# A first expert stage that runs on lists of tokens, and a causal mask of the last attention added by TensorE

**Profile.** The page is one execution under the profiler, slowest core; times in us unless marked ns, Lnnn a source line. Parts: engine busy times, 40 slices in busy tenths (PEclk is TensorE's granted clock), DMA queues, the critical chain, the costliest instruction groups (busy, mean ns, idle before and its releaser), DMA issues. The chain is left out here.

```text
span 4418.6 us, 98145 instructions
## 1 busy us (share of the span) xinstructions
PE 3746.2 (85%) x38180; PEld 2049.0 (46%) x38180; DVE 3217.2 (73%) x4905; ACT 2715.3 (61%) x5216; POOL 615.0 (14%) x1602
## 2 busy tenths in 40 slices
PE   3659999999999979999957698999999975889337
PEld 2434444444444448888845233333333323555236
DVE  6569999999999955555565798899999968554414
ACT  3538888878888853333336487788888872443135
POOL 3001111111111100000000000000000000443254
PEclk9879999999999979999979799999999987995568
DMA  4863333333323210000029524423323214110113
GB/s 156 266 171 59 59 57 53 63 55 54 64 51 65 53 59 1 0 0 0 0 67 273 123 56 87 93 48 61 57 51 60 48 41 130 41 41 28 73 26 95
DMA packets 309636, 307.82 MB, mean 70 GB/s; under 512 B 34854, under 2 KB 248810, under 8 KB 308328
## 3 DMA queue, kind: packets, MB, share of 16 engines
q1 hardware_dynamic: 305128, 298.43, 29.4%
q0 software_dynamic: 4096, 3.74, 0.3%
HBM read 181.09 MB, written 124.56 MB: 69 GB/s over the span
## 5 line engine op out<-in xcount | busy, mean ns | idle before, releaser
L863 ACT ACTIVATE arenaA<-psum 128x512 f32<-128x512 f32 (+2 forms) x3840 | 2031.1, 580 | 628.1 <-PE psum L766 393.8
L887 DVE TENSOR_REDUCE mp<-psum 128x2 f32<-128x802 f32 x2048 | 1967.0, 991 | 201.3 <-PE psum L718 152.9
L718 PE MATMUL psum<-kst,arenaA 48*128 48x401 bf16 x4096 | 1012.8, 345 | 135.8 <-DVE mp L887 74.9
L766 PE MATMUL psum<-arenaA,kst 51*128 51x256 bf16 (+1 forms) x6656 | 1069.5, 274 | 17.0 <-DMA arenaA<-mrow 15.5
L807 PE MATMUL psum<-arenaA,arenaB 128*32 128x256 f32 x13312 | 1069.1, 393 | 2.4 <-ACT osb L871 2.3
L766 PEld LDWEIGHTS psum<-arenaA,kst 51*128 51x128 bf16 (+1 forms) x6656 | 404.9, 97 | 652.6 <-ACT arenaA L863 550.3
L718 PEld LDWEIGHTS psum<-kst,arenaA 48*128 48x128 bf16 x4096 | 310.2, 94 | 338.4 <-DVE mp L887 229.0
L807 PEld LDWEIGHTS psum<-arenaA,arenaB 128*32 128x32 f32 x13312 | 262.8, 108 | 339.2 <-issue 172.3
L1327 ACT ACTIVATE arenaB<-psum,stat 128x512 f32<-128x512 f32 x256 | 175.9, 687 | 358.7 <-PE psum L1282 358.7
L1398 DVE SCALAR_TENSOR_TENSOR arenaB<-psum,stat,arenaB 128x512 f32<-128x512 f32 x256 | 191.5, 748 | 281.2 <-ACT arenaB L1327 272.4
L891 DVE TENSOR_REDUCE mps<-psum 128x6 f32<-128x768 f32 x256 | 245.3, 959 | 129.7 <-PE psum L729 127.6
(11 more groups left out here) (219 smaller groups left out, 4289.1 us busy)
## 6 DMA issues: line engine op xcount, KB each, us to landing
kx_d<-arenaB SPq DMA_DIRECT2D x96, 400.2 KB
kst<-kx_d SPq DMA_DIRECT2D x256, 150.1 KB
kst<-kx_d SPq DMA_DIRECT2D x256, 100.1 KB
vx_d<-arenaB SPq DMA_DIRECT2D x32, 768.0 KB
arenaB<-vx_d SPq DMA_DIRECT2D x32, 768.0 KB
arenaB<-in_ctxT SPq DMA_DIRECT2D x32, 400.2 KB, 5.3
kst<-kx_d SPq DMA_DIRECT2D x256, 50.0 KB
qs_d<-arenaB SPq DMA_DIRECT2D x48, 256.0 KB, 3.4
```

The lines of the kernel that those rows point to most:

```text
L718: return pe.matmul(psum[:, bank, 0:SC], qst[rows, g, hp, qt * P:(qt + 1) * P], kst[rows, g, hp, k0:k0 + SC], start=True, stop=True)
L766: last = pe.matmul(ps[:, hp, :], kst[rows, g, hp, t * P:t * P + m], qst[rows, g, hp, :], start=True, stop=True)
L863: act.activation(p_ring[0:m, grp % 4, 2 * e:2 * e + 2, 0:n], psum[0:m, t_bank(c, q, u, e), 0:2 * n].rearrange("p (j q) -> p j q", j=2), AC ...
L887: dve.tensor_reduce(mp[:, par, qt, hp:hp + 3:2, quarter], psum[:, bk:bk + 2, 0:SC], AX.X, ALU.max, negate=True).then_inc(s.s_free, 1)
```

**Starting point.**

- median of 3 runs: 4411.38 us (4376.97 to 4412.38)
- the profiled execution: 4420.33 us, its span 4418.6 us
- TensorE matmul (PE) busy: 3746.2 us, 85%
- VectorE (DVE) busy: 3217.2 us, 73%
- ScalarE (ACT) busy: 2715.3 us, 61%
- GpSimd (POOL) busy: 615.0 us, 14%
- mean granted TensorE clock: 0.913

**Reference program.**

```python
# first expert layer: x is normalised, E=8 experts, K=2, D=128, F=512
probs = jax.nn.softmax(jnp.einsum('bsd,ed->bse', x, router_w), axis=-1)
token_probs, probs_idx = jax.lax.top_k(probs, K)
gates = jnp.sum(token_probs[..., None] * jax.nn.one_hot(probs_idx, E, dtype=x.dtype), axis=-2)
def body(acc, params):
    w1w, w1b, w2w, w2b, wgw, wgb, g = params
    y = jax.nn.gelu(jnp.einsum('bsd,fd->bsf', x, wgw) + wgb, approximate=False)
    h = y * (jnp.einsum('bsd,fd->bsf', x, w1w) + w1b)
    out = jnp.einsum('bsf,df->bsd', h, w2w) + w2b
    return (acc + out * g[..., None], None)

# last attention: 16 heads of 8 channels, T=256
scores = jnp.einsum('bqhd,bkhd->bhqk', q, k) / math.sqrt(hd)
scores = jnp.where(causal, scores, -1000000000.0)
probs = jax.nn.softmax(scores, axis=-1)
attn = jnp.einsum('bhqk,bkhd->bqhd', probs, v).reshape(Bb, Tt, d) @ Wproj
```

**Patch.** The dense stage b goes. Its place takes a stage on lists as in e, with lists of up to 4096 rows for each expert, since this layer drops no token. A table made by VectorE names, for each of 23 blocks of 512 rows, the expert and the first row; every engine reads the expert's number into a register at each block, and the weights of that expert are split anew for each block. The lists' memory is filled with rows that point nowhere during the first attention, in ten DMAs. In the last attention the causal mask is added to the transposed scores by two small matmuls for each pair of heads, and GpSimd's select after the exponential goes.

```diff
         mask_qk = sb("mask_qk", [P, 2, P], BF16)
+        mask_kq = sb("mask_kq", [P, 2, P], BF16)
...
+        xb_d = scratch("xb_d", [E * TOK + 512, RW], F32)
...
                     if not c.cross:
+                        for h in range(2):
+                            pe.matmul(ps[:, hp, 0:P], sel64[half64, h, :], mask_kq[half64, h, :], start=False, stop=False,
+                                      skip_group_check=True)
                         last = pe.matmul(ps[:, hp, :], pick[half64, hp, e, :], mrow[half64, g % 2, own * P:T],
                                          start=False, stop=(hp == 1), skip_group_check=True)
                 else:
...
-                if own is None:
+                if own is None or not c.cross:
                     pe.wait_ge(s.p_ready, q * c.NT + 2 * u + 2)
                 else:
...
-                if c.self_ and not c.cross:
-                    mask(q, 0)
                 if q + 1 < NQ4:
                     if q:
                         pool.wait_ge(s.pv_done, q * c.NG)
                     copies(q + 1)
-                if c.self_:
-                    if c.cross:
-                        mask(q, 0)
+                if c.self_ and c.cross:
+                    mask(q, 0)
                     mask(q, 1)
+
+        FILLS = 10
 
...
+                if c.name == "a" and q % 5 == 4 and q < 5 * FILLS:
+                    n = slice(26 * (q // 5), 26 * (q // 5) + 26)
+                    sp.dma_start(xb_d.rearrange("(p n) w -> p n w", p=P)[:, n],
+                                 fill[:, :].unsqueeze(1).to_broadcast([P, 26, RW])).then_inc(filled_b, 16)
...
-        def ffn_pe(pe, c):
-            s = c.ff
-
...
-            def up(m, bank, ch, k, done):
-                r = ch % 2
-                pe.matmul(psum[:, bank, :], wh[:, k, m, :], xl[:, r, :], start=True, stop=False)
-                pe.matmul(psum[:, bank, :], wl[:, k, m, :], xh[:, r, :], start=False, stop=False)
-                pe.matmul(psum[:, bank, :], wh[:, k, m, :], xh[:, r, :], start=False, stop=True).then_inc(done, 1)
...
+            if c.capacity:
+                link(dve.tensor_scalar(r_a, r_c, float(CAP), FAR, ALU.is_gt, ALU.mult))
+            else:
+                link(tt(t_n, src[:, TILES - 1, :], tot[:, TILES - 1, :], ALU.add))
+            link(dve.scalar_tensor_tensor(r_c, rank[:, :, :], -float(c.region), r_c, ALU.mult, ALU.add))
+            if c.capacity:
+                link(tt(r_c, r_c, r_a, ALU.add))
             for one, place, j in ((r_1, r_p1, 0), (r_2, r_p2, 1)):
                 link(tt(r_b, one, r_c, ALU.mult))
                 link(dve.tensor_reduce(place, r_b, AX.X, ALU.add))
-                dve.tensor_scalar(slot_of[:, j, :], place, float(E * CAP - 1), None, ALU.add).then_inc(s.placed, 1)
+                dve.tensor_scalar(slot_of[:, j, :], place, float(E * c.region - 1), None, ALU.add).then_inc(s.placed, 1)
             link(tt(r_1, r_1, L, ALU.mult))
             link(dve.tensor_reduce(r_g1, r_1, AX.X, ALU.add))
             dve.tensor_copy(xr[:, :, C + 2], r_g1).then_inc(s.placed, 1)
             link(tt(r_2, r_2, L, ALU.mult))
             link(dve.tensor_reduce(r_g2, r_2, AX.X, ALU.add))
             dve.tensor_tensor(xr[:, :, C + 3], r_g2, r_g1, ALU.subtract).then_inc(s.placed, 1)
...
+            if not c.capacity:
+                pack_table(dve, link)
...
-            pool.wait_ge(filled, 32)
+            pool.wait_ge(c.filled, c.fills)
             for t in range(TILES):
                 for j in range(2):
-                    pool.indirect_dma_start(xe_d, bass.IndirectOffsetOnAxis(slot_of[:, j, t:t + 1], 0), xr[:, t, :], None,
-                                            bounds_check=E * CAP - 1, oob_is_err=False).then_inc(s.sent, 16)
+                    pool.indirect_dma_start(c.lists, bass.IndirectOffsetOnAxis(slot_of[:, j, t:t + 1], 0), xr[:, t, :], None,
+                                            bounds_check=E * c.region - 1, oob_is_err=False).then_inc(s.sent, 16)
 
         MT = E * CAP // 256
...
+        BT = 2 * TOK // 512 + E - 1
...
+        def pack_table(dve, link):
+
+            link(dve.tensor_scalar(t_n, t_n, 1.0 / 512, None, ALU.mult))
+            more = r_a[:, 0:E, :]
+            link(dve.tensor_tensor(more, t_n.unsqueeze(2).to_broadcast([P, E, E]),
+                                   ordinal[:, 0:E].unsqueeze(1).to_broadcast([P, E, E]), ALU.is_gt))
+            link(dve.tensor_reduce(t_c, more, AX.X, ALU.add))
...
+            link(dve.tensor_scalar(tab_row, t_j, float(E * TOK), None, ALU.min))
+
+        def expert_of(eng, t):
+
+            return eng.value_load(tab_e[0:1, t:t + 1], min_val=0, max_val=E - 1)
+
...
+        def pack_sp(sp, c):
+            s = c.pk
+            sp.wait_ge(c.ls.sent, 16 * 2 * TILES)
+            for t in range(BT):
+                r = t % 4
+                if t >= 4:
+                    sp.wait_ge(s.turned, t - 3)
+                    sp.wait_ge(s.row, t - 3)
+                at = sp.value_load(tab_row[0:1, t:t + 1], min_val=0, max_val=E * TOK)
+                sp.dma_start(pt_x[:, r], xb_d[bass.ds(at, 512)].rearrange("(h p) w -> p h w", p=P)).then_inc(s.loaded[r], 16)
+            for r in range(2):
+                sp.wait_ge(s.scattered[r], 64 * ((BT - r + 1) // 2))
+            rows = ye_d.rearrange("(t p j) c -> p t j c", p=P, j=2)
+            for i in range(4):
+                sp.dma_start(yl[:, 8 * i:8 * i + 8], rows[:, 8 * i:8 * i + 8]).then_inc(yl_loaded[i], 16)
+
+        def pack_pe(pe, c):
+            s = c.pk
+
...
+            def turn(t):
+                r = t % 4
+                pe.wait_ge(s.loaded[r], 16 * (t // 4 + 1))
+                if t >= 2:
+                    pe.wait_ge(s.xlo, t - 1)
+                for h in range(4):
+                    last = pe.transpose(psum[:, 6 + t % 2, h * P:(h + 1) * P], pt_x[:, r, h, 0:C], ident[:, :])
+                last.then_inc(s.turned, 1)
+
+            def up(t, k, m, done):
+                q, r = FC * t + k, t % 2
+                to = psum[:, 2 * m + q % 2, :]
+                pe.matmul(to, wh[:, k, m, :], xl[:, r, :], start=True, stop=False)
+                pe.matmul(to, wl[:, k, m, :], xh[:, r, :], start=False, stop=False)
+                pe.matmul(to, wh[:, k, m, :], xh[:, r, :], start=False, stop=True).then_inc(done, 1)
+
+            def ups(t, k):
+                q = FC * t + k
+                if k == 0:
+                    pe.wait_ge(s.xlo, t + 1)
+                pe.wait_ge(s.wlo, q + 1)
+                if q >= 2:
+                    pe.wait_ge(s.y, q - 1)
+                up(t, k, 0, s.g)
+                if q >= 2:
+                    pe.wait_ge(s.h, q - 1)
+                up(t, k, 1, s.u)
+
+            def down(t, k, e):
+                q = FC * t + k
+                pe.wait_ge(s.h, q + 1)
+                if k == 0 and t >= 2:
+                    pe.wait_ge(s.sum, t - 1)
+                for h in range(4):
+                    last = pe.matmul(psum[:, 4 + t % 2, h * C:(h + 1) * C], pt_h[q % 4][:, h * P:(h + 1) * P],
+                                     w_out[:, bass.ds(e, 1), k, :].rearrange("p e c -> p (e c)"), start=(k == 0 and h == 0),
+                                     stop=(k == FC - 1), skip_group_check=True)
+                last.then_inc(s.o, 1)
+
+            turn(0)
+            was = None
+            for t in range(BT):
+                e = expert_of(pe, t)
+                for k in range(FC):
+                    ups(t, k)
+                    if k == 1 and t + 1 < BT:
+                        turn(t + 1)
+                    if k:
+                        down(t, k - 1, e)
+                    elif t:
+                        down(t - 1, FC - 1, was)
+                was = e
+            down(BT - 1, FC - 1, was)
...
+            def w_high(t, k, e):
+                if t:
+                    act.wait_ge(s.u, FC * (t - 1) + k + 1)
+                act.activation(wh[:, k, :, :].unsqueeze(2), raw(k, e), ACT.Copy).then_inc(s.whi, 1)
+
+            def x_high(t):
+                act.wait_ge(s.turned, t + 1)
+                if t >= 2:
+                    act.wait_ge(s.u, FC * (t - 1))
+                act.activation(xh[:, t % 2, :], psum[:, 6 + t % 2, :], ACT.Copy).then_inc(s.xhi, 1)
+
+            def scale(t):
+                r = t % 2
+                act.wait_ge(s.sum, t + 1)
+                act.wait_ge(s.row, t + 1)
+                if t >= 2:
+                    act.wait_ge(s.scattered[r], 64 * (t // 2))
+                for h in range(4):
+                    act.activation(pt_out[:, r, h, :], pt_sum[:, r, h, :], ACT.Copy, scale=pt_gain[:, t % 4, h:h + 1])\
+                       .then_inc(s.out, 1)
...
+            for t in range(BT):
+                for k in range(FC):
+                    q = FC * t + k
+                    act.wait_ge(s.g, q + 1)
+                    if k == 0:
+                        act.wait_ge(s.bias, t + 1)
+                    if q >= 2:
```

(218 more changed lines are left out.)

293 lines of the change are left out of this document (75 added, 218 removed).

**Forecast.** The prediction took TensorE to bound the first expert stage and to be nearly busy in the last attention. Its sum was 4411 - 210 + 50 + 5 = 4256 us, 8 times in 10 between 4170 and 4360.

**Outcome.** Run time went down by 5.1%.

The kernel after takes 4167.39 us (median of 4 runs, 4164.87 to 4184.46), the kernel before 4394.18 us (4 runs, 4376.85 to 4412.38): a ratio of 0.9492, 95% interval 0.9432 to 0.9551. The profiled runs have spans of 4163.0 and 4418.6 us.

What follows compares the result with a forecast made beforehand.

Steps and rivals of the forecast that it cites:

- gain in the first expert stage: First expert stage: lists in place of the dense stage take it from 600 to 390 us, 210 us saved.
- loss in the last attention: Last attention: sixteen added mask matmuls per group of four heads cost TensorE time at both clocks, taken as 50 us.
- the main cause: First expert stage: TensorE bounds it, and lists leave 23 blocks of 512 tokens where 64 took about 580 us.
- TensorE bounds the blocks: First expert stage: other engines' work fits beside TensorE; 10.6 us a block, 245 us for 23 blocks.
- a start at the lower clock: First expert stage with lists: the blocks begin at a lower clock, adding 10 us.
- The register load of the expert's number: First expert stage, each block: carried within 10.6 us; in the slow case register loads stretch blocks to 15 us, +100 us.
- The added work lies in the open: First expert stage: table, scatters, drain, first load and tail run with other engines idle, about 135 us.
- the drain: First expert stage, after the scatters: a wait of 20.6 us, read from the last expert stage.
- the biases' transposes: First expert stage: the biases' transposes and products go, saving about 20 us.
- The fills in the first attention: First attention: filling the larger list may delay its loads by 5 us.
- The start: Whole kernel before the change: the time from which the forecast's sum begins, 4411 us.
- The forecast's slow case: Last attention wholly at the lower clock (+195 us), register loads stretching expert blocks (+100 us): 4550 us; slower given 0.03.

**Why the prediction was right in direction, and where its terms were off.**

The forecast was 4256 us, with a gain in the first expert stage of 210 us, a loss in the last attention of 50 us and one in the first attention of 5 us. It measured 4167.39 us, just under the lower end of the range of 4170 to 4360 us. The direction and the main cause held. The failed step is the loss in the last attention; the saving in the first expert stage was sized 42 us too small.

**The main cause.** The first expert stage went from 615.8 to 364.2 us because TensorE, which bound it, has 23 blocks of 512 tokens to multiply in place of 64: these took 228.8 us in place of 587.4. With the lists alone, the mask left to GpSimd, the kernel took 4157.19 us, ratio 0.9487; with the mask alone 4389.17 us against 4381.39 us, ratio 1.0012. The lists bring the whole gain, and the mask brings nothing.

**TensorE bounds the blocks: right, at a lower price than forecast.** Both before and after it was busy 50.00 of 50 us there. Eight more blocks made the stage 76.5 us longer, 9.56 us a block, which is what 60 of the 315 matmul records that pass in 50 us take. The forecast had put 10.6 us on a block and 10 us on a start at the lower clock, 255 us in all; the 23 blocks took 228.8 us with their first load. The register load of the expert's number, feared as a stall, cost nothing that shows, and the weight split hid beside TensorE.

**The added work lies in the open: right, but the close total is partly luck.** Table, scatters, drain, first load and the way back were put at 135 us from the last expert stage. Counted in the same way they measured about 129 us: 12.4 for the rows' places, 81.6 for the scatters, 6.4 for the drain, 2.9 for the first load and 25.3 for the way back. The scatters (82) and the way back (25) were met; the drain was put at 20.6 us and took 6.4, and some 5 us were left for the table, where the places took 12.4. Through a stretch of 50 us of this work TensorE, VectorE and ScalarE did nothing. That is why the stage, in which TensorE's busy time fell by 375 us (600.6 to 225.6), became only 252 us shorter. The dense stage had been put at 600 us against 615.8: the softmax and choice of experts, 10.1 us, were left out, and its blocks took 587.4 us where 580 were forecast.

```profile
1653.19 5.67 PE L1215 MATMUL psum<-ident,osb 128*8 128x128 f32 x32 [10.50 <-DVE osb L1169]
...
1671.42 0.77 PE L1280 MATMUL psum<-xl,wh 128*128 128x512 f32 x1 [3.49 <-DVE xl L1358]
```

These two lines of the kernel before are the start of the biases' transposes, right behind the choice of experts, and of the first block; the stage had begun at 1643.06 us. So 18.2 us went to the biases there, where 20 were forecast.

**The last attention loses 50 us: wrong, the failed step.** The forecast priced the sixteen matmuls by a profile in which the clock had fallen to half for the last third of the stage, took that mix for a property of the kernel, and let the low clock carry most of the loss (43 of its 63 to 73 us, cut to 50). The low clock comes in some runs of the kernel and not in most: the profiled run's time was 4420 us at a mean granted clock of 0.913, while 21 of 24 runs of the same kernel since lie between 4371 and 4391 us at 0.925 to 0.931, and the other three, 4406 to 4425 us, show 0.912 to 0.920. With the lists alone and the select kept, the stage took 440.2 us against 488.4 us in the profile before; its groups ran at 1.00, but for one stretch of 50 us at 0.93. At the high clock the sixteen matmuls raise TensorE's busy time in 50 us from 42.9 to 45.4 us and fill mostly idle time: 455.0 and 455.7 us with the matmuls, 440.2 with the select, 15 us more by the profiles and 8 to 10 us by the medians (4389.17 against 4381.39, and 4167.39 against 4157.19). The 32.7 us by which the profiles differ are thus no gain of the mask: some 48 us of clock less 15 us of matmuls. With select and matmuls together the kernel took 4170.47 us, so the select and its wait cost about 3 us; the forecast had said a few at most.

Whether the matmuls also make the fall of the clock rarer stays open: of 34 runs with the select 6 lay 25 us or more above the median of their kernel, of 24 with the matmuls in its place none. But one run of the kernel after lay 17 us above, with a mean granted clock of 0.869 against 0.910 to 0.911 in the other three, so with the matmuls in place, too, it was lower somewhere. Of none of these seven is there a trace that shows where.

**The fills in the first attention: right in kind, sized too small.** 5 us were forecast, and the stretch grew by 14.6 us, of which 12.1 came back in the profile once the fills were moved. Two of ten fills were issued in the same turn as the load of the values. There the two halves of that load took 6.20 and 5.48 us to issue behind the fill, and the copy of the row maxima that the next group needs was issued behind both, at 634.62 us; the timeline of the queue after:

```profile
622.36 0.43 SPq L1127 DMA_DIRECT2D xb_d<-fill  x1
622.84 6.20 SPq L1100 DMA_DIRECT2D arenaB<-vx_d  x1
629.09 5.48 SPq L1101 DMA_DIRECT2D arenaB<-vx_d  x1
634.62 2.94 SPq L1094 DMA_DIRECT2D arenaA<-mrow  x4
```

TensorE then fell to 3.66 busy of 6 us and its clock to 0.50:

```profile
636.00:642.00 6.00, 3.66 (x46) 1.70 (x41) 2.12 (x3) 1.94 (x5) 2.00 (x5) 0.73 0.51 136
642.00:648.00 6.00, 6.00 (x49) 2.21 (x46) 4.03 (x7) 3.85 (x7) 1.60 (x7) 0.50 0.47 83
```

With the fills moved off these turns the same two instructions took 0.43 and 0.73 us:

```profile
621.22 0.43 SPq L1100 DMA_DIRECT2D arenaB<-vx_d  x1
621.70 0.73 SPq L1101 DMA_DIRECT2D arenaB<-vx_d  x1
625.57 2.94 SPq L1094 DMA_DIRECT2D arenaA<-mrow  x4
```

The clock stayed at 1.00 in these stretches and the kernel took 4154.3 us, 13.1 us less. The Trainium skill, "DMA: Bandwidth & Descriptors", section "Queues, rings and completion order", says that an engine of the queue takes its descriptors in the order of the ring; the rows fit this, as the small copy paid for what stood ahead of it, but they show the order of the issues only, and no run here shows the order within a ring.

**A term that was not seen: 14.8 us in the second cross attention.** The new stage keeps its biases where the keys' rows of ones had stood, so GpSimd writes these again, 21.59 us, just as VectorE begins the normalisation. Two VectorE instructions of 0.17 us took 9.51 and 8.40 us beside it. With the biases in another place they took 0.17 us and the kernel 4148.13 us, 19.3 us less. The second write is in the change's code, and the forecast had no term for it.

Summed with the medians of the mask: -251.6 + 14.6 + 14.8 + 8 is -214 us, the distance from 4381.39 to 4167.39 us; as terms of profiles and of medians are mixed here, so close a match is partly luck. From the forecast of 4256 us down to 4167 us lead 42 us of the first expert stage, 42 of the mask and 30 of the start, less 10 of the fills and 15 of the write that was not seen. The start is 4411 us, the median of three runs of which two lay near 4412 us; 17 runs since have 4381.39. The forecast's slow case, 4550 us, has a slip: it adds 195 us for the last attention to a sum that already holds 50 us for it, and comes to about 4500 us without that.

**What to carry to other kernels.**

A sparse stage pays for the bound engine's work that it drops, and its lists cost what the scatters cost in the open: read that from a stage that already has them, term by term. Here the scatters were met within 1 us, the drain behind them missed by 14 us. Before a stage's clock enters a sum, ask whether it belongs to the kernel or to the one run that was profiled, and compare that run's own time with the others. Side work on an idle engine or in a queue still has a place in time: a fill ahead of a small urgent copy, and a write beside an engine that waits for it, gave back 13 and 19 us once moved.

**What the runs showed of the hardware.**

VectorE's TENSOR_SCALAR on 128x8 elements waited out each of GpSimd's two memsets (9.51 and 8.40 us against 0.17), while a TENSOR_TENSOR beside the second kept its 1.23 us. The Trainium skill, "SBUF — State Buffer", section "Who interferes with whom", says that `tensor_scalar` can take a mode in which it needs the port that GpSimd uses, and that a `tensor_tensor` with two inputs there contends only with a GpSimd instruction that reads; both agree with these rows, down to an instruction of eight columns. The other half of the second rule shows in the kernel before: beside a TENSOR_TENSOR of GpSimd, which reads and took 8.82 us, a TENSOR_TENSOR of VectorE took 8.34 us in place of 1.23.

In the last attention of the profile before the clock lay at half for some 140 us while TensorE was busy nearly all of the time (49.81 of 50 us in one stretch). In the 20 us ahead of the fall it had been busy 8.56 and 8.59 of 10 us, as in the stretches before. With the lists alone the same stage dipped to 0.83 in two stretches of 10 us and was back at 1.00 in the next one each time. What tips it was not found.
